# A vision retention block: TensorE's loop without a fixed place in a fetch block, and two norm chains per image with their root in PSUM

**Profiler page.** The page is one execution under the profiler, slowest core; times in us unless marked ns, Lnnn a source line. Parts: engine busy times, 40 slices in busy tenths (PEclk is TensorE's granted clock), DMA queues, the critical chain, the costliest instruction groups (busy, mean ns, idle before and its releaser), DMA issues.

```text
span 3698.0 us, 144930 instructions
## 1 busy us (share of the span) xinstructions
PE 3526.4 (95%) x61812; PEld 3341.9 (90%) x61812; DVE 2602.4 (70%) x7799; ACT 2149.7 (58%) x4170; POOL 1777.0 (48%) x1518
## 2 busy tenths in 40 slices
PE   7989999899998999989999899998999989999899
PEld 7979999799997999979998799987999879998799
DVE  5687666776668766686666866668666686666865
ACT  4565665556556566565665656656565565655655
POOL 0067820678106781067810677106770167702677
PEclk9999999899999999999999999999999999999999
DMA  3332223322233223332233322333223332233321
GB/s 106 102 102 76 78 87 101 93 76 78 87 100 101 72 78 89 99 101 71 75 96 97 96 76 73 97 97 95 76 70 100 100 93 77 67 111 96 92 75 55
DMA packets 408940, 324.62 MB, mean 88 GB/s; under 512 B 27776, under 2 KB 387456, under 8 KB 408448
## 3 DMA queue, kind: packets, MB, share of 16 engines
q1 hardware_dynamic: 408448, 317.71, 29.4%
HBM read 212.75 MB, written 104.86 MB: 86 GB/s over the span
## 4 chain that ended last, share of the span: by engine, by line
PE 84%; DVE 10%; issue 2%; ACT 2%; SPq 0%; DMA 0%; POOL 0%; ACTq 0%; DVEq 0%; POOLq 0%
PE ps L573 45%; PE ps L711 16%; DVE probs L1012 5%; PE ps L597 5%; PE ps L609 5%; PE ps L638 5%; PE ps L565 5%; PE ps L626 4%; ACT img L820 2%; DVE bn L930 1%; DVE img L1042 1%; DVE rstd L952 0%; DVE newton L951 0%; ACT cols L826 0%; DVE ps L976 0%
## 5 line engine op out<-in xcount | busy, mean ns | idle before, releaser
L1012 DVE TENSOR_TENSOR probs<-ps,decay 80x800 f32<-80x800 f32 (+2 forms) x1024 | 960.0, 977 | 144.4 <-PE ps L626 82.1
L491 POOL COPY cols<-img 128x400 f32<-128x400 f32 x256 | 229.1, 899 | 1366.6 <-PE ps L573 1180.9
L524 POOL TENSOR_TENSOR act_t<-img,act_t 128x512 fp32r<-128x512 f32 x400 | 518.6, 1296 | 426.6 <-ACT act_t L899 408.8
L895 ACT ACTIVATE img<-ps,up_bias 128x256 f32<-128x256 f32 x800 | 332.3, 466 | 640.2 <-PE ps L573 639.8
L573 PE MATMUL ps<-h_t,w_qkv 128*128 128x256 f32 x4608 | 627.1, 288 | 2.2 <-DVE shared L1021 0.2
L711 PE MATMUL ps<-w_down,act_t 128*128 128x256 f32 x4800 | 623.2, 286 | 4.3 <-POOL act_t L524 4.3
L573 PE MATMUL ps<-h_t,w_up 128*128 128x256 f32 x4800 | 621.8, 287 | 1.7 <-DVE h_t L1001 1.7
L573 PEld LDWEIGHTS ps<-h_t,w_up 128*128 128x128 f32 x4800 | 602.2, 196 | 2.9 <-DVE h_t L1001 2.8
L711 PEld LDWEIGHTS ps<-w_down,act_t 128*128 128x128 f32 x4800 | 586.2, 191 | 13.8 <-ACT img L895 4.9
L573 PEld LDWEIGHTS ps<-h_t,w_qkv 128*128 128x128 f32 x4608 | 569.5, 190 | 14.6 <-issue 5.0
L834 ACT ACTIVATE img<-ps,qk_bias 128x256 f32<-128x256 f32 x800 | 333.9, 468 | 295.4 <-PE ps L573 295.4
(11 more groups left out here) (81 smaller groups left out, 5265.6 us busy)
## 6 DMA issues: line engine op xcount, KB each, us to landing
v_own<-v_rows SPq DMA_DIRECT2D x432, 200.0 KB, 2.8
img<-in_x SPq DMA_DIRECT2D x232, 256.0 KB, 2.8
v_rows<-shared SPq DMA_DIRECT2D x400, 128.0 KB, 2.2
out<-img SPq DMA_DIRECT2D x200, 256.0 KB, 2.2
shared<-in_x SPq DMA_DIRECT2D x168, 256.0 KB, 3.0
shared<-v_rows SPq DMA_DIRECT2D x80, 200.0 KB, 2.5
img<-in_L_conv_ffn_w SPq DMA_DIRECT2D x2, 512.0 KB, 8.1
img<-in_L_conv_qkv_w SPq DMA_DIRECT2D x1, 768.0 KB, 6.1
```

Of the source, the lines that this page charges most:

```text
L491: pool.tensor_copy(by_line(cols[:, i % 2, j]), lines((q_img, k_img)[j], i)).then_inc(copied[ON_POOL], 1)
L524: pool.tensor_tensor(act_t[:, 1, ks], act_f[:, ks], act_t[:, 0, ks].bitcast(F32), ALU.subtract).then_inc(act_lo[half], 1)
L895: last = act.activation(act_f[:, k], rot[half][:, i * STRIP:(i + 1) * STRIP], ACT.Gelu, bias=up_bias[:, k:k + 1])
L1012: dve.tensor_tensor(probs[:, i % 2, heads].rearrange("p e (l n) -> p e l n", l=LINES), ps[:H, first:last + 1, 0:CH].rearrange("p e (l n) - ...
```

**Starting point.**

- time, median of 3 runs: 3702.35 us (3696.03 to 3709.52)
- profiled execution: time, span: 3699.76 us, 3698.0 us
- granted clock of TensorE, mean: 0.983
- busy: PE, PEld, DVE, ACT, POOL: 95%, 90%, 70%, 58%, 48% of the span
- chain that ended last, by engine: PE 84%, DVE 10%, issue 2%, ACT 2%
- DMA queue that carries instructions, q8: 352 packets, 5.77 MB
- the same queue from 652 to 722 us (passes of a loop): 2 packets
- the 24 matmuls of L573 ps<-h_t,w_up in a slot of the third stage at full clock: 3.04 us

**Reference program.**

```python
def _L0_conv_ref(x, ...):
    residual = x
    h = layer_norm(x, ln1_g, ln1_b)
    q, k, v = jnp.split(h @ qkv_w + qkv_b, 3, axis=-1)
    h = retention(q, k, v, decay_h, decay_w, 8)
    h = h @ proj_w + proj_b
    x = residual + h * gamma
    residual = x
    h = layer_norm(x, ln2_g, ln2_b)
    h = gelu(h @ ffn_w1 + ffn_b1) @ ffn_w2 + ffn_b2
    return residual + h

def retention(q, k, v, decay_h, decay_w, num_heads):
    # q, k, v: (b, head, h, w, 32)
    qk_h = einsum('bnhwc,bnHwc->bnhHw', q, k) * decay_h[None, :, :, :, None]
    out_h = einsum('bnhHw,bnHwc->bnhwc', qk_h, v)
    qk_w = einsum('bnhwc,bnhWc->bnhwW', q, k) * decay_w[None, :, None, :, :]
    out_w = einsum('bnhwW,bnhWc->bnhwc', qk_w, v)
    return (out_h + out_w) * 0.5
```

**Patch.** TensorE's loop over the column chunks is built without the fixed place: its head lies where the code ahead of it ends, with no padding. The chains of the next image's first two pairs of strips (slots 23 and 26 of the third stage) use a new function, which `chain_second` now shares: variance plus epsilon and the root are in PSUM bank 7, the steps are ordered (y * -v/2) * y instead of (y * y) * -v/2, and a copy takes the root to SBUF at the end. All other chains of the first norm stay as they were.

```diff
-        var_eps2, root2 = bank[7][:, CH:CH + T], bank[7][:, CH + T:CH + 2 * T]
...
-                with nc.Fori(FIRST_COL // VBUF, LAST_PASS // VBUF, engines=bass.OrderedEngineSet([mybir.EngineType.PE]),
-                             head_slot={mybir.EngineType.PE: 0}) as four:
+                with pe.Fori(FIRST_COL // VBUF, LAST_PASS // VBUF) as four:
...
+            def chain_in_bank(mv, rstd, shift, tiles, step, steps_before, done):
+
+                ve, y = bank[7][:, CH:CH + tiles], bank[7][:, CH + 2 * T:CH + 2 * T + tiles]
+                nh, t = neg_half[:, 0:tiles], newton[:, 0:tiles]
+                dve.tensor_scalar(ve, mv[:, 0:tiles, 1], EPS, None, ALU.add).then_inc(step, 1)
+                dve.wait_ge(step, steps_before + 1)
+                dve.tensor_scalar(y.bitcast(I32), ve.bitcast(I32), -0.5, RSQRT_SEED,
+                                  ALU.mult, ALU.add).then_inc(step, 1)
+                dve.tensor_scalar(nh, ve, -0.5, None, ALU.mult).then_inc(step, 1)
+                n = 3
+                for _ in range(NEWTON_STEPS):
+                    for op in (lambda: dve.tensor_tensor(t, y, nh, ALU.mult),
+                               lambda: dve.tensor_tensor(t, y, t, ALU.mult),
+                               lambda: dve.scalar_tensor_tensor(out=y, in0=t, scalar=1.5, in1=y,
+                                                                op0=ALU.add, op1=ALU.mult)):
+                        dve.wait_ge(step, steps_before + n)
+                        op().then_inc(step, 1)
+                        n += 1
+                dve.wait_ge(step, steps_before + n)
+                dve.tensor_copy(rstd[:, 0:tiles], y).then_inc(root_taken, 1)
+                dve.scalar_tensor_tensor(out=shift[:, 0:tiles], in0=mv[:, 0:tiles, 0], scalar=-1.0, in1=y,
+                                         op0=ALU.mult, op1=ALU.mult).then_inc(done, 1)
...
+            def chain_ahead(b, p):
+
+                n, tiles = b * PAIRS1 + p, len(pair_strips(p)) * T
+                dve.wait_ge(mv1_done, tiles1(b, p))
+                chain_in_bank(mv1[:, p % 2], rstd1[:, p % 2], shift1[:, p % 2], tiles, chain1_step, n * CHAIN1, shift1_done)
...
                 if more and s in (STRIPS - 2, STRIPS + 1):
-                    chain_first(b + 1, (s - (STRIPS - 2)) // 3)
+                    chain_ahead(b + 1, (s - (STRIPS - 2)) // 3)
```

More of the change, by code:

```diff
@@ L961, in chain_second @@
             def chain_second(b, s):
                 n = strip_no(b, s)
-                mv, rstd, shift = mv2[:, s % 2], rstd2[:, s % 2], shift2[:, s % 2]
-                nh, t, y = neg_half[:, 0:T], newton[:, 0:T], root2
                 dve.wait_ge(mv2_done, (n + 1) * T)
[L967 to L984, removed]
+                chain_in_bank(mv2[:, s % 2], rstd2[:, s % 2], shift2[:, s % 2], T, chain2_step, n * CHAIN2, shift2_done)
+            def chain_ahead(b, p):
+                n, tiles = b * PAIRS1 + p, len(pair_strips(p)) * T
+                dve.wait_ge(mv1_done, tiles1(b, p))
+                chain_in_bank(mv1[:, p % 2], rstd1[:, p % 2], shift1[:, p % 2], tiles, chain1_step, n * CHAIN1, shift1_done)
```

**Forecast.** TensorE was taken to bound the kernel, busy for 95% of the span. The loop's 46 us and the chains' 27 us made 73 us of 3702, so 3629 us, range 3605 to 3690.

**Outcome.** New time over old: 0.9927, so faster.

| | before | after |
|---|---|---|
| time, median | 3699.41 us (8 runs, 3694.45 to 3710.29) | 3674.42 us (8 runs, 3656.81 to 3687.74) |
| ratio, after to before | | 0.9927, 95% interval 0.9904 to 0.9951 |
| profiled execution: span, mean granted clock | 3698.0 us, 0.983 | 3680.0 us, 0.982 |

The change saves 25 us (18 to 36), a third of the 73 us that were forecast, and the time lies inside the forecast range of 3605 to 3690 us. The runs of the changed kernel lie further apart than those of the kernel before (31 us against 16), and the granted clock that is recorded for each goes with them: 3656.81 us at 0.991, 3687.74 us at 0.980.

What follows compares the result with a forecast made beforehand.

Steps and rivals of the forecast that it cites:

- The chains: Next image's first-norm steps: about 3.1 us earlier, ending TensorE's 14.9 us of waits, plus 7 x 1.7 us of clock: 27 us.
- The loop: TensorE's column-chunk loop entries, eight images: no padding branch saves 17 us idle and the lower clock after it, 46 us.
- the 29 us that the prediction counted for it: Matmuls after the loop's entry: less low clock saves 8 us in the second image, about 3 us in each other seven.
- The way to the other side: TensorE's loop body spans one block too many; each of 56 back edges pays 2.4 us: about 3850 us; slower 0.11.

**Why the prediction was right about the chains and wrong about the loop.**

**What was measured, and its main cause.** The kernel became 25 us faster, ratio 0.9927 (0.9904 to 0.9951). The main cause is that the two chains of small VectorE steps for the next image moved from SBUF to PSUM: with that alone the kernel took 3675.8 us against 3701.8, ratio 0.9932 (0.9912 to 0.9952). The loop without its fixed place, alone, took 3690.9 us against 3701.8, 0.9972 (0.9957 to 0.9988), so 10 us. The two gains alone add up to 35 us, at the edge of the measured 25 (18 to 36); the changed kernel's own time scatters by 31 us from run to run with its granted clock. A second sample of it, with 64 empty instructions that moved nothing, took 3661.3 us against 3701.8, 0.9889 (0.9865 to 0.9912), so 41 us. What the loop adds on top of the chains is thus known only roughly, from nothing to some 15 us.

**The chains: forecast 27 us, measured 25 with them alone.** The prediction said that single steps of the chain are held for over a microsecond, that TensorE waits 2.1 us for what follows, seven times, and then works 1.7 us longer each time after the wait. All of that was in the trace of before, on the path that set the end, and all is gone after. The timelines of before show TensorE's wait and who held the steps:

```profile
935.99 1.06 PE L565 MATMUL ps<-ident,img 128*128 128x128 f32 x4 [2.13 <-DVE h_t L1001]
...
929.30 2.69 POOL L524 TENSOR_TENSOR act_t<-img,act_t 128x512 fp32r<-128x512 f32 x2 [1.23 <-ACT act_t L899]
...
930.86 1.15 DVE L951 TENSOR_TENSOR newton<-newton,neg_half 128x4 f32<-128x4 f32 x1
...
931.95 1.29 POOL L483 TENSOR_TENSOR img<-img,down_bias 128x512 f32<-128x512 f32 x1
```

GpSimd's three operations of 1.3 us lie end to end from 929.30 to 933.24 us. Three steps of VectorE are held, and each ends where one of them ends: the step at 929.38 us (1.25 us) ends at 930.63, with the first, the one at 930.86 us at 932.01, with the second, and the one at 932.05 us at 933.27, with the third; then every step takes 0.16 us again. The same three steps are held seven times, in the first chain for each of the next seven images. With the variance and the root in PSUM, the steps run beside the same GpSimd work, from 925.03 to 927.71 us, without a wait. The Trainium skill, "SBUF — State Buffer", section "Who interferes with whom", has this as a lock: a VectorE instruction with two inputs in SBUF and a GpSimd instruction that reads SBUF exclude each other for the whole instruction. The trace agrees for the second and the third held step, 1.15 and 1.22 us against 0.16, whose two inputs lie in SBUF; after the change no step of the chain has more than one there. The first held step has a single input in SBUF, so the two inputs are not its reason; why it was held is not shown, only that it too ended with a GpSimd operation and takes 0.17 us now that it reads and writes PSUM. The new order of the products and the copy came together with the move, and no run took them apart.

**The loop: forecast 46 us, measured 10. This is the step that failed.** The prediction took the 2.2 to 3.0 us of idle time at each of the eight entries for the price of a branch, and counted it, with the lower clock that followed, as a clean gain. The kernel before at the entry in the second image, 2.44 us of idle time and then the lower clock:

```profile
648.80 1.25 PE L626 MATMUL ps<-cols 32*80 32x80 f32 x40 [2.44 <-issue]
649.98 1.56 PE L638 MATMUL ps<-probs,shared 80*32 80x80 f32 x40
```

The idle time at the entry did go. What took its place:

- The first pass now stops in itself. Before, the first 20 us of the eight rings held 29.8 us of idle time, 20.6 of it at the entries; after, with no wait at an entry, 30.3 us: 11.3 us of stops with no releaser, 4.9 us of waits for loads that the entry's wait had hidden, and 4.9 us more under VectorE's name, at least part of which are such stops as well. In the loop's change alone it was 28.4 us.
- These stops are the fetch of instructions. They come every 124 matmuls (248 of 256 instructions); with 128 instructions added at the start of the kernel they came 62 matmuls earlier, with 320 (64 beyond a block) 30 to 32 earlier; and with the loop written out they came at every block, one for each 3.8 us, and the kernel took 122 us more. A block of these small matmuls lasts 3.1 us at the full clock, so new code falls behind by 0.7 us a block; at the lower clock it lasts 4.7 us, and the fetch keeps up. That is why the trace of before has no stop in the first pass: in all eight images the loop ran most of it at the lower clock (6.7 us or more of its 10.4 to 12.2 us), in which the fetch is hidden. Of the changed kernel's 14 stops inside a run of the rings' matmuls, 13 came at the full clock and the other, of 0.19 us, 2.4 us after a fall. And with the chains alone changed and the loop at its fixed place, the one image whose first pass had the full clock from the head on stopped as well, for 0.86 us.
- The clock still falls. It did in all eight rings before, and in six of eight after, for longer in some; the mean granted clock of the rings was 0.92 in both profiles. In the six it fell 2.5 to 12.9 us behind the loop's head, with no wait at the entry, so the clock falls without that wait too, and the 29 us that the prediction counted for it did not come: the matmuls of the eight rings were busy for 550.8 us after and 543.7 before, in one profiled execution each. In the loop's change alone they were busy for 6 us less than before, and that is where most of its 10 us lie. The two rings without a fall took 73.7 and 75.1 us against 77 to 82 with one.

So we read the entry's wait and the first pass's stops as two places for one debt: the code of the first pass has to be fetched, about three blocks for each image, and the ring's matmuls use it faster than it comes. What exactly makes the clock fall in one image and not in the next was not settled; the scatter of the changed kernel comes with it.

The Trainium skill, "Runtime: NRT & Kernel Launch", section "Instruction fetch mechanics", says that the engine fetches in blocks of 16 KiB (256 instructions) in sequence, and that a taken branch to code outside its window waits for a fetch. The trace agrees: 5.77 MB in 352 packets, and 2.2 to 3.0 us at a branch over padding. The same section of the Trainium skill also says that crossing a block costs little and is mostly hidden. Here that holds for the 256-column matmuls of the linear stages (1.7 us of idle time ahead of 4800 of them before the change) and not for the 80-column ones of the ring, where a block's end cost 0.2 to 1.6 us in the changed kernel; the measurement decides.

**The way to the other side that the prediction named: an arbitrary place of the loop's head makes each of the 56 branches back to it pay.** It did not happen. With the head in other places (the changed kernel and two that moved its code) the later passes kept their pace, and the instruction queue moved 351 or 352 packets in each. TensorE kept the loop's body wherever it lay.

**What to carry to other kernels.**

Idle time without a releaser ahead of a block of small matmuls may be the fetch of their code, and then removing the branch only moves it: count the matmuls from one stop to the next, and if they make up 256 instructions, moving the code does not pay, as three places of the head showed here; shorter code, or code that is used again, should, though no run here tried a shorter first pass. A loop is worth keeping where small matmuls are issued faster than a block of their code arrives (here 3.1 against 3.8 us). When single small steps on VectorE take over a microsecond and end with an operation of GpSimd, moving operands to PSUM can free them, as it did here, and it pays where another engine waits for the end of that chain, here 25 us.

**What the runs showed of the hardware that was not expected.**

- New code reached TensorE at one block of 256 instructions in 3.8 us in the written-out ring, while the DMA engines moved 90 GB/s. At the lower clock it hardly shows: of the 14 stops inside a run of matmuls in the changed kernel one, of 0.19 us, lies there.
- A float32 matmul of the kernel is two matmuls and two weight loads of the trace: 32 added matmuls gave 64 and moved the code by half a block.
- 64 empty instructions ahead of a wait moved nothing: the stops inside the first pass came after the same matmuls as without them.
